# Strassen products from step 6 of a block, with the difference sums on GpSimd

## The chip, the cores and the metric

The kernel runs on one core of a Trainium2 chip. The metric is the device time of one execution in microseconds, the median of several runs. An execution's engines work side by side: TensorE (matmuls, with weight loads that overlap them), VectorE, ScalarE, GpSimd, and SyncE, which here only issues DMA transfers. They wait for each other through semaphores that the program places itself.

## The reference, cut to what matters

There are N = 8192 rows of 256 features, a 0/1 adjacency of 8192 x 8192, and two weight matrices of 128 x 256.

```python
Qn = _cos_normalize(x @ Wq.T)                 # 8192 x 128
Kn = _cos_normalize(x @ Wk.T)
att = softmax(where(adj > 0, Kn @ Qn.T, -9e15), axis=1)
prop = att @ x                                # 8192 x 256
mask = (adj.sum(axis=1) > 0)[:, None]
prop = mask * prop + (1 - mask) * x
out = layernorm(x + 0.5 * prop + 0.5 * x)
```

As the scores are cosines, the kernel needs no running maximum: it takes the exponentials, multiplies them by the adjacency and normalises the rows at the end.

## The kernel before, in words

**Tiling.** The 8192 rows of the result are worked in 16 blocks of 512 rows. Within a block, 32 steps go over the 8192 neighbours, 256 at a time (two tiles of 128). A step has four parts. *Scores*: six matmuls of 512 columns (lines 803 to 805), f16 with a high and a low half of each factor. *Exponentials*: ScalarE takes them from PSUM (line 385); VectorE multiplies them by the mask (line 531); ScalarE rounds them to f16, the high part `ph` (line 380, `high`); VectorE subtracts to get the low part `pl` (line 537, `low`). *Mask*: ScalarE packs the adjacency to bytes (line 374) and, in every odd step, VectorE transposes it (line 522). *Weighted sum*: features times exponentials, accumulated in PSUM over the whole block.

**The weighted sum, plain and Strassen.** With the features' halves `xh` and `xl`, a step needs xh·ph, xh·pl and xl·ph. A plain step (`plain`) does all three with 12 matmuls of 512 columns. In a Strassen step the first two products stay direct (`direct`, eight matmuls), and xl·ph, a 2x2 product of 128 x 256 pieces, is done with Strassen's seven products of 256 columns (`strassen`, line 842) in place of four of 512. The seven need sums of feature pieces (`t_sum`, made once in block 1, lines 550 to 558) and four sums of pieces of `ph`, made for two steps at a time. These stand in `s_sums`: line 575 makes s3 and s1 as one double difference of 1024 columns, then lines 577 and 579 make s2 = a11 - s1 and s4 = a12 - s2, each of 512 columns and each waiting for the sum before it. Steps 0 to `PLAIN` - 1 of a block are plain and the others Strassen, in blocks 1 to 14; blocks 0 and 15 have none. The `ph` tensor holds four steps (`EB`), the sums tensor two pairs.

**Order.** Each engine's queue is written out by hand; an engine works in order. In its step e, TensorE first does the scores of step e, then the direct (or plain) products of step e - 3 (`LAG`), then the Strassen products of step e - 4 (`LAG_S`). Step `PLAIN` + 3 of a block therefore has direct products alone, and step 2 of the next block has two sets of Strassen products. ScalarE does, in step e, the exponentials of e, the rounding of e - 1 and a packing. VectorE does the mask of e, the low half of e - 1, in odd steps a transpose, and then what comes beside: in even steps from `PLAIN` + 2 on the sums of the pair e - 2, e - 1 (`s_sums`), with the last pair's in step 0 of the next block. The results of the block before are finished in the next one: in steps 3 and 4 VectorE adds the Strassen pieces, in 7 it makes row factors, in 9 and 10 row products (line 621), in 10 and 11 row statistics (line 627), and in 13 moments (lines 634 to 642). GpSimd then makes the rows' scale and shift (`rows_std`, lines 339 and 341), and ScalarE normalises the rows in steps 15 and 16 (line 422). In blocks 1 to 15 that is all that GpSimd does; in block 0 it also subtracts features (lines 316 and 323). DMA transfers are issued from SyncE's queue, and from ScalarE's for the weights and the last stores.

TensorE waits ahead of the Strassen products for the last sum of the pair:

```python
pe.wait_ge(s_made, SUMS * (PAIRS * (i - 1) + (m - PLAIN) // 2 + 1))
```

Of the kernel before, what the change touches and what calls it, by code (L numbers as in the profile page):

```python
# [5 lines left out]
FP32, FP16 = mybir.dt.float32, mybir.dt.float16  # L6
INT32, INT8 = mybir.dt.int32, mybir.dt.int8
ALU, ACT, AX = mybir.AluOpType, mybir.ActivationFunctionType, mybir.AxisListType


def adjacency_attention(nc, x, x_t, adj, w_t_q, w_t_k, out):
# [18 lines left out]
    H = w_t_q.shape[1]  # L30
    P = 128
    QUADS, LANES = 4, 32
    TB = 4
    BLOCKS = N // (P * TB)
    ROWS = P * TB
    DH = D // P
    DF = D - 1
    STEP = 2
    STEPS = N // P // STEP
# [6 lines left out]
    LAG_S = 4  # L46
    LAG_0 = 2
    E_ROWS = 6
    PLAIN = 10
    AHEAD = 4  # L50
    EB = 4
    HK = STEP * P
# [13 lines left out]
    with ctx:  # L66
        def sb(name, shape, dt):
            return ctx.enter_context(nc.sbuf_tensor(name, shape, dt))

        def sem(name):  # L70
            return ctx.enter_context(nc.semaphore(name))
# [5 lines left out]
        t_sum = sb("t_sum", [P, STEPS - PLAIN, 4, P], FP16)  # L77
# [12 lines left out]
        xt = sb("xt", [P, 2, DH, TB * P], FP32)  # L90
        ident = sb("ident", [P, P], FP32)
        minus_half = sb("minus_half", [P, TB], FP32)
        w_t = sb("w_t", [P, DH, 2 * H], FP32)
        ss = sb("ss", [P, TB], FP32)
        ss_c = sb("ss_c", [P, TB], FP32)
        rn = sb("rn", [P, TB], FP32)
# [13 lines left out]
        shift = sb("shift", [P, TB], FP32)  # L110


        xs = [x_row[:], y[:]]
        sq = acc_s[:, 0, :]
        qkn = acc_s[:, 1, :]
# [37 lines left out]
        adj_loaded = [sem("adj_loaded0"), sem("adj_loaded1")]  # L153
        k_next = sem("k_next")
        FIN = 5 + 2 * TB + 7
        ADDS, SUMS = 5, 3
        PAIRS = (STEPS - PLAIN) // 2
        adj_packed, mask_ready = sem("adj_packed"), sem("mask_ready")
        scores_ready, exp_done, masked = sem("scores_ready"), sem("exp_done"), sem("masked")
        hi_done, lo_done, av_done = sem("hi_done"), sem("lo_done"), sem("av_done")  # L160
# [11 lines left out]
        def with_loop(eng, start, stop, by, body):  # L172
            with eng.Fori(start // by, stop // by) as i:
                body(i * by)
# [120 lines left out]
        @block.gpsimd  # L295
        def _(pool):
            nc.gpsimd.memset(ident[:], 0.0).then_inc(ident_set, 1)
            pool.wait_ge(ident_set, 1)
            nc.gpsimd.affine_select(out=ident[:], in_=ident[:], compare_op=ALU.not_equal, fill=1.0, base=0,
                                    pattern=[[-1, P]], channel_multiplier=1).then_inc(ident_set, 1)  # L300
            nc.gpsimd.memset(minus_half[:], -0.5).then_inc(const_set, 1)
            nc.gpsimd.memset(half_m[:], 0.0).then_inc(y_free, LOAD)
            nc.gpsimd.memset(xh[:, :, DF:D], 1.0).then_inc(const_set, 1)
            nc.gpsimd.memset(xl[:, :, 1:4:2, P - 1:P], 0.0).then_inc(const_set, 1)
            pool.wait_ge(const_set, 3)

            def inverse_norm(h):
                pool.wait_ge(clamped, h + 1)
                nc.gpsimd.tensor_tensor(rn[:], ss_c[:], minus_half[:], ALU.pow).then_inc(rn_ready, 1)  # L309

            def x_less(h):

                b, t = h // 2, 2 * (h % 2)
                pool.wait_ge(xs_loaded[b % 2], LOAD * (b // 2 + 1))
                two = xs[b % 2][:, t:t + 2, :]
                nc.gpsimd.tensor_tensor(two[:, :, 0:DF], two[:, :, 0:DF], two[:, :, DF:D].to_broadcast([P, 2, DF]),
                                        ALU.subtract).then_inc(x_diff, 1)

            def x_low(h):
                b, t = h // 2, 2 * (h % 2)  # L320
                pool.wait_ge(x_hi, h + 1)
                low = xl[:, h, :, :].rearrange("p (u f) c -> p u (f c)", u=STEP)
                nc.gpsimd.tensor_tensor(low[:, :, 0:DF], xs[b % 2][:, t:t + 2, 0:DF],
                                        xh[:, TB * b + t:TB * b + t + 2, 0:DF], ALU.subtract).then_inc(x_lo, 1)

            for h in range(AHEAD):
                inverse_norm(h)
            for n in range(STEPS):
                x_less(n)
                if n + AHEAD < STEPS:  # L330
                    inverse_norm(n + AHEAD)
                x_low(n)

            def rows_std(i):

                pool.wait_ge(fin, FIN * (i + 1))

                wait(pool, y_done, TB * i)
                nc.gpsimd.tensor_tensor(rstd[:], var_e[:], minus_half[:], ALU.pow).then_inc(pow_done, 1)  # L339
                pool.wait_ge(pow_done, i + 1)  # L340
                nc.gpsimd.tensor_tensor(shift[:], mean[:], rstd[:], ALU.mult).then_inc(rstd_ready, 1)
            rows_std(0)
            with_loop(pool, 1, BLOCKS - 1, 1, rows_std)
            pool.wait_ge(last_var, 1)
            pool.wait_ge(y_done, TB * (BLOCKS - 1))
            nc.gpsimd.tensor_tensor(rstd[:], var_e[:], minus_half[:], ALU.pow).then_inc(last_rstd, 1)
# [148 lines left out]
        def _(dve):  # L495
# [47 lines left out]
            def t_sums(g, k):  # L543

                half = (STEPS - PLAIN) // 2
                b11, b12, b21, b22 = [xl[:, PLAIN + half * g:PLAIN + half * (g + 1), j, :] for j in range(4)]
                t1, t2, t3, t4 = [t_sum[:, half * g:half * (g + 1), j, :] for j in range(4)]
                if k == 0:
                    dve.wait_ge(x_lo, PLAIN + half * (g + 1))
                    nc.vector.tensor_tensor(t1, b12, b11, ALU.subtract).then_inc(t_made, 1)  # L550
                elif k == 1:
                    nc.vector.tensor_tensor(t3, b22, b12, ALU.add).then_inc(t_made, 1)
                elif k == 2:
                    dve.wait_ge(t_made, 4 * g + 1)
                    nc.vector.tensor_tensor(t2, b22, t1, ALU.add).then_inc(t_made, 1)
                else:
                    dve.wait_ge(t_made, 4 * g + 3)
                    nc.vector.tensor_tensor(t4, b21, t2, ALU.subtract).then_inc(t_made, 1)

            def s_sums(i, n, e):  # L560

                made = SUMS * (PAIRS * (i - 1) + (e - 2 - PLAIN) // 2)
                if isinstance(i, int) and i == 1 and e == PLAIN + 2:

                    dve.wait_ge(projected, STEPS)

                dve.wait_ge(av_done, n - 4)
                dve.wait_ge(hi_done, n)
                slot = (e - 2) % EB
                pair = ph[:, slot:slot + 2, :].rearrange("p w (k c) -> p w k c", k=4)  # L570

                a11, a12 = pair[:, :, 0, :], pair[:, :, 2, :]
                s3_s1 = sums[:, slot // 2, :, 0:2, :]
                s1, s2, s4 = [sums[:, slot // 2, :, k, :] for k in (1, 2, 3)]
                nc.vector.tensor_tensor(s3_s1, pair[:, :, 0:2, :], pair[:, :, 1:4:2, :], ALU.subtract).then_inc(s_made, 1)
                dve.wait_ge(s_made, made + 1)
                nc.vector.tensor_tensor(s2, a11, s1, ALU.subtract).then_inc(s_made, 1)
                dve.wait_ge(s_made, made + 2)
                nc.vector.tensor_tensor(s4, a12, s2, ALU.subtract).then_inc(s_made, 1)


# [86 lines left out]
            def turn(i, m0):  # L668
                n0 = STEPS * i + m0
                for s in range(TURN):  # L670
                    n = n0 + s
                    n_c = n0 + s // CHUNK_STEPS * CHUNK_STEPS
                    masks(n, n_c, s)
                    low(n - 1, (s - 1) % EB)
                    if s % CHUNK_STEPS == CHUNK_STEPS - 1 and not (isinstance(n, int) and n == TOTAL - 1):
                        transpose_mask(n_c + CHUNK_STEPS, s // CHUNK_STEPS % 2 ^ 1)
                    e = m0 + s
                    one = isinstance(i, int) and i == 1
                    if e == 0 and not one:
                        s_sums(i - 1, n, STEPS)  # L680
                    if e >= PLAIN + 2 and e % 2 == 0 and not (isinstance(i, int) and i == BLOCKS - 1):
                        s_sums(i, n, e)
                    if one and e < 8:
                        t_sums(e // 4, e % 4)
                    if e in (LAG, LAG + 1) and not one:
                        for k in two(e - LAG):
                            add(i - 1, k)
                    if e == E_ROWS + 1:
                        row_factors(i - 1)
                    if e in (E_ROWS + 3, E_ROWS + 4):  # L690
                        row_prop(i - 1, two(e - E_ROWS - 3))
                    if e in (E_ROWS + 4, E_ROWS + 5):
                        row_stats(i - 1, two(e - E_ROWS - 4))
                    if e == E_ROWS + 7:
                        row_moments(i - 1)
# [314 lines left out]
```

## Time and profile before

| | us |
|---|---|
| median of 3 runs | 2079.34 (2078.23 to 2079.61) |
| the profiled execution's own time | 2078.5 |
| its span, first to last instruction | 2076.7 |
| busy: TensorE | 2050.0 (99%) |
| busy: VectorE | 1776.2 (86%) |
| busy: ScalarE | 1643.1 (79%) |
| busy: GpSimd | 138.6 (7%) |

The busy times are the sums of an engine's instructions over the span. Successive matmuls overlap in the records: a matmul of 512 columns is listed at 379 ns, while the starts of two lie some 0.22 us apart, so a step's length is read from one start to a later start of the same kind. VectorE's instructions too start slightly before the one ahead of them ends. The granted TensorE clock was 0.998 of full speed (2.4 GHz) over the span.

### The profile page before, as it was taken

What the parts mean: (1) busy time and instruction counts of PE and PEld (TensorE: products, weight loads), DVE (VectorE), ACT (ScalarE), POOL (GpSimd) and SP (SyncE); (2) the same over time, 40 slices, a digit from 0 to 9 for tenths busy, and PEclk for the clock granted to TensorE, in tenths of its full rate; (3) what the DMA queues carried; (4) which work ended last, traced back from release to release, by engine and by line L of the source; (5) the groups of instructions that cost most, each with busy time, mean ns of one, the idle gap of its engine ahead of it and who ended that gap; (6) DMA issues with size and microseconds to landing.
All of it is one profiled execution on the core that took longest, in us unless ns stands there. A gap on an engine that the chain in (4) does not pass through costs nothing.

```text
span 2076.7 us, 34260 instructions
## 1 busy us (share of the span) xinstructions
PE 2050.0 (99%) x10652; PEld 1068.4 (51%) x10652; DVE 1776.2 (86%) x2305; ACT 1643.1 (79%) x1863; POOL 138.6 (7%) x137
## 2 busy tenths in 40 slices
PE   7999999999999999999999999999999999999997
PEld 4555455454555545455554545555454554545543
DVE  6888898988889888888988889898888988888875
ACT  6777887878788787878878788787878878787874
POOL 4445000000000000000000000000000000000000
PEclk9999999999999999999999999999999999999999
DMA  8777776766767667576766767676676766667672
GB/s 191 193 195 180 147 165 138 159 145 128 166 137 163 133 150 156 128 165 136 166 134 131 164 137 165 127 167 141 133 162 134 167 135 151 144 138 166 127 162 51
DMA packets 557403, 310.21 MB, mean 149 GB/s; under 512 B 20272, under 2 KB 545584, under 8 KB 557360
## 3 DMA queue, kind: packets, MB, share of 16 engines
q1 hardware_dynamic: 556624, 309.15, 69.1%
q10 hardware_dynamic: 736, 0.52, 0.1%
q8 instruction: 23, 0.38, 0.1%
q14 instruction: 20, 0.16, 0.0%
HBM read 297.53 MB, written 12.06 MB: 149 GB/s over the span
## 4 chain that ended last, share of the span: by engine, by line
PE 90%; issue 4%; DVE 2%; DMA 1%; POOL 1%; ACT 1%; SPq 1%; POOLq 0%; ACTq 0%; DVEq 0%
PE acc L864 13%; PE acc L866 13%; PE acc L842 11%; PE sc L805 10%; PE sc L804 10%; PE sc L803 10%; PE acc L880 6%; PE acc L884 6%; PE acc L882 6%; PE acc L778 2%; DVE ex L531 1%; PE acc L824 1%; PE acc L823 1%; PE acc L822 1%; POOL rn L309 1%
## 5 line engine op out<-in xcount | busy, mean ns | idle before, releaser
L531 DVE SCALAR_TENSOR_TENSOR ex<-mask,ex 128x1024 f32<-128x1024 int8 x512 | 645.9, 1262 | 226.2 <-ACT ex L385 222.3
L385 ACT ACTIVATE ex<-sc 128x1024 f32<-128x1024 f32 x512 | 523.6, 1023 | 373.6 <-PE sc L805 371.8
L537 DVE TENSOR_TENSOR pl<-ex,ph 128x1024 f16<-128x1024 f32 x512 | 624.1, 1219 | 9.4 <-ACT ph L380 9.3
L374 ACT ACTIVATE packed<-raw 128x1024 int8<-128x1024 int32 x512 | 541.8, 1058 | 1.9 <-DMA raw<-adj 1.9
L380 ACT CAST ph<-ex 128x1024 f16<-128x1024 f32 x512 | 531.4, 1038 | 0.4 <-DVE ex L531 0.4
L866 PE MATMUL acc<-pl,xh 128*128 128x512 f16 x1232 | 466.9, 379 | 0.0
L864 PE MATMUL acc<-ph,xh 128*128 128x512 f16 x1232 | 466.9, 379 | 0.0
L803 PE MATMUL sc<-kk,qh 128*128 (+1 forms) x1024 | 388.1, 379 | 0.0
L804 PE MATMUL sc<-kk,qh 128*128 (+1 forms) x1024 | 388.1, 379 | 0.0
L805 PE MATMUL sc<-kk,ql 128*128 (+1 forms) x1024 | 388.1, 379 | 0.0
L880 PE MATMUL acc<-ph,xh 128*128 128x512 f16 x684 | 259.2, 379 | 2.1 <-ACT acc_s L391 2.1
L882 PE MATMUL acc<-pl,xh 128*128 128x512 f16 x684 | 259.2, 379 | 0.0
L884 PE MATMUL acc<-ph,xl 128*128 128x512 f16 x684 | 259.2, 379 | 0.0
L864 PEld LDWEIGHTS acc<-ph,xh 128*128 128x128 f16 x1232 | 120.5, 98 | 145.4
L866 PEld LDWEIGHTS acc<-pl,xh 128*128 128x128 f16 x1232 | 120.5, 98 | 145.4
L522 DVE STREAM_TRANSPOSE mask<-packed 128x512 int32<-128x512 int32 x256 | 180.1, 703 | 0.8 <-ACT packed L374 0.8
L842 PE MATMUL acc<-ph,xl 128*128 128x256 f16 x616 | 167.9, 273 | 0.0
L805 PEld LDWEIGHTS sc<-kk,ql 128*128 128x128 f16 x1024 | 100.2, 98 | 120.8
L842 PE MATMUL acc<-xt,t_sum 128*128 128x256 f16 x924 | 151.2, 273 | 0.0
L339 POOL TENSOR_TENSOR rstd<-var_e,minus_half 128x4 f32<-128x4 f32 x15 | 29.1, 1942 | 1745.5 <-DVE var_e L642 1745.5
L804 PEld LDWEIGHTS sc<-kk,qh 128*128 128x128 f16 x1024 | 100.2, 98 | 86.3
L803 PEld LDWEIGHTS sc<-kk,qh 128*128 128x128 f16 x1024 | 100.2, 98 | 86.2 <-DVE kk L516 0.2
(108 smaller groups left out, 1671.7 us busy)
## 6 DMA issues: line engine op xcount, KB each, us to landing
raw<-adj SPq DMA_DIRECT2D x1024, 256.0 KB, 4.5
x_row<-x SPq DMA_DIRECT2D x96, 128.0 KB, 3.7
xt<-x_t SPq DMA_DIRECT2D x15, 512.0 KB, 5.8
out<-y SPq DMA_DIRECT2D x60, 128.0 KB, 3.9
y<-x SPq DMA_DIRECT2D x32, 128.0 KB, 2.6
k_split<-acc_s SPq DMA_DIRECT2D x14, 256.0 KB, 5.2
kk<-k_split SPq DMA_DIRECT2D x14, 256.0 KB, 4.1
xt<-x_t SPq DMA_DIRECT2D x2, 256.0 KB, 4.2
```

The costliest lines, as they stand in the source:

```text
L374: nc.scalar.activation(packed[:, slot, g * part:g * (part + 1), :], raw[slot][:, g * part:g * (part + 1), :], ACT.Sign).then_inc(adj_packe ...
L380: nc.scalar.copy(ph[:, slot, :], ex[:, slot, :]).then_inc(hi_done, 1)
L385: nc.scalar.activation(ex[:, s % EB, :], sc[:, (s + 1) % 2].rearrange("p a n -> p (a n)"), ACT.Exp, scale=1.0 / SCALE ** 2).then_inc(exp_d ...
L531: nc.vector.scalar_tensor_tensor(both, mask[:, slot, :, STEP * pair:STEP * (pair + 1)].rearrange("p n a -> p a n"), 0.0, both, ALU.is_gt, ...
L537: nc.vector.tensor_tensor(pl[:, slot, :], ex[:, slot, :], ph[:, slot, :], ALU.subtract)\
L803: nc.tensor.matmul(place, q_hi, k_hi, start=True, stop=False)
L804: nc.tensor.matmul(place, q_hi, k_lo, start=False, stop=False)
L805: last = nc.tensor.matmul(place, q_lo, k_hi, start=False, stop=True)
L842: return nc.tensor.matmul(place, features, exps, start=start, stop=last_step, skip_group_check=True)
L864: nc.tensor.matmul(acc[:, f, :], x_hi_f, ph[:, slot, cols], start=False, stop=False, skip_group_check=True)
L866: nc.tensor.matmul(acc[:, f, :], x_hi_f, pl[:, slot, cols], start=False, stop=False, skip_group_check=True)
L880: nc.tensor.matmul(acc[:, f, :], x_hi_f, ph[:, slot, cols], start=(m == 0 and u == 0), stop=False, skip_group_check=True)
```

## The change

`PLAIN` falls from 10 to 6, so that steps 6 to 9 of blocks 1 to 14 become Strassen steps and the sums of a block go from 11 pairs to 13. The double difference (s3 and s1) goes to GpSimd's queue, in the even step where VectorE had it; a new semaphore `s_first` tells that it is there. VectorE makes s2 and s4 in the odd step after, behind mask, low half and transpose. GpSimd's `rows_std` of the block before stands between its differences of steps 14 and 16. `t_sum` grows by four steps, and the weights `w_t` of the projections, which had a tensor of their own, are put into its last two steps; VectorE waits for the end of the projections before it writes there.

```diff
-    PLAIN = 10
+    PLAIN = 6
-        w_t = sb("w_t", [P, DH, 2 * H], FP32)
+        w_t = t_sum[:, STEPS - PLAIN - 2:STEPS - PLAIN].rearrange("p e k c -> p (e k c)").bitcast(FP32)\
+                   .rearrange("p (h n) -> p h n", h=DH)
-        ADDS, SUMS = 5, 3
+        ADDS, SUMS = 5, 2
+        s_first = sem("s_first")
...
-            rows_std(0)
-            with_loop(pool, 1, BLOCKS - 1, 1, rows_std)
+
+            def s_sums(i, e):
+
+                n = STEPS * i + e
+                if isinstance(i, int) and i == 1 and e == PLAIN + 2:
+
+                    pool.wait_ge(projected, STEPS)
+
+                pool.wait_ge(av_done, n - 4)
+                pool.wait_ge(hi_done, n)
+                slot = (e - 2) % EB
+
+                pair = ph[:, slot:slot + 2, :].rearrange("p w (k c) -> p w k c", k=4)
+                nc.gpsimd.tensor_tensor(sums[:, slot // 2, :, 0:2, :], pair[:, :, 0:2, :], pair[:, :, 1:4:2, :],
+                                        ALU.subtract).then_inc(s_first, 1)
+
+            def whole(i):
+
+                for e in range(PLAIN + 2, 16, 2):
+                    s_sums(i, e)
+                rows_std(i - 1)
+                for e in range(16, STEPS + 2, 2):
+                    s_sums(i, e)
+            whole(1)
+            with_loop(pool, 2, BLOCKS - 1, 1, whole)
+            rows_std(BLOCKS - 2)
...
                 if k == 0:
+
+                    dve.wait_ge(projected, STEPS)
                     dve.wait_ge(x_lo, PLAIN + half * (g + 1))
...
-            def s_sums(i, n, e):
...
-                dve.wait_ge(av_done, n - 4)
-                dve.wait_ge(hi_done, n)
+            def s_sums(i, e):
+
+                pairs = PAIRS * (i - 1) + (e - 2 - PLAIN) // 2
+                dve.wait_ge(s_first, pairs + 1)
                 slot = (e - 2) % EB
...
-                nc.vector.tensor_tensor(s3_s1, pair[:, :, 0:2, :], pair[:, :, 1:4:2, :], ALU.subtract).then_inc(s_made, 1)
-                dve.wait_ge(s_made, made + 1)
                 nc.vector.tensor_tensor(s2, a11, s1, ALU.subtract).then_inc(s_made, 1)
-                dve.wait_ge(s_made, made + 2)
+                dve.wait_ge(s_made, SUMS * pairs + 1)
                 nc.vector.tensor_tensor(s4, a12, s2, ALU.subtract).then_inc(s_made, 1)
...
-                    if e == 0 and not one:
-                        s_sums(i - 1, n, STEPS)
-                    if e >= PLAIN + 2 and e % 2 == 0 and not (isinstance(i, int) and i == BLOCKS - 1):
-                        s_sums(i, n, e)
+                    if e == 1 and not one:
+                        s_sums(i - 1, STEPS)
+                    if e >= PLAIN + 3 and e % 2 == 1 and not (isinstance(i, int) and i == BLOCKS - 1):
+                        s_sums(i, e - 1)
```

## Rows read from the trace of the kernel before

**Rows 1.** The page's span, and its busy time (share of the span) and instructions by engine

```profile
span 2076.7 us, 34260 instructions
PE 2050.0 (99%) x10652; PEld 1068.4 (51%) x10652; DVE 1776.2 (86%) x2305; ACT 1643.1 (79%) x1863; POOL 138.6 (7%) x137
```

**Rows 2.** Waits: engine, tile, line <- whom: us in total, times, longest

```profile
ACT ex L385 <- PE sc L805: 371.8, 448, 1.9
...
PE acc L880 <- ACT acc_s L391: 2.1, 1, 2.1
```

**Rows 3.** Timeline, ScalarE and one weight load: start, length, engine, line, [idle before]

```profile
984.07 1.02 ACT L385 ACTIVATE ex<-sc 128x1024 f32<-128x1024 f32 x1 [0.18 <-PE sc L805]
...
999.61 1.02 ACT L385 ACTIVATE ex<-sc 128x1024 f32<-128x1024 f32 x1 [0.97 <-PE sc L805]
...
1002.63 1.02 ACT L385 ACTIVATE ex<-sc 128x1024 f32<-128x1024 f32 x1
1003.55 1.04 ACT L380 CAST ph<-ex 128x1024 f16<-128x1024 f32 x1
...
1006.42 1.02 ACT L385 ACTIVATE ex<-sc 128x1024 f32<-128x1024 f32 x1 [0.87 <-PE sc L805]
...
1011.51 0.10 PEld L842 LDWEIGHTS acc<-ph,xl 128*128 128x128 f16 x1
...
1078.42 1.02 ACT L385 ACTIVATE ex<-sc 128x1024 f32<-128x1024 f32 x1 [0.87 <-PE sc L805]
```

**Rows 4.** Timeline of VectorE, steps 9 to 15 of one block

```profile
985.12 1.22 DVE L531 SCALAR_TENSOR_TENSOR ex<-mask,ex 128x1024 f32<-128x1024 int8 x1 [1.53 <-ACT ex L385]
...
991.29 0.87 DVE L621 SCALAR_TENSOR_TENSOR y<-acc_s,r_half,y 128x255 f32<-128x255 f32 x2
992.19 0.75 DVE L627 BATCH_NORM_STATS2 stats<-y 128x6 f32<-128x256 f32 x2
992.89 1.22 DVE L531 SCALAR_TENSOR_TENSOR ex<-mask,ex 128x1024 f32<-128x1024 int8 x1
...
1000.66 1.22 DVE L531 SCALAR_TENSOR_TENSOR ex<-mask,ex 128x1024 f32<-128x1024 int8 x1
...
1003.57 0.12 DVE L634 TENSOR_TENSOR mean<-stats 128x4 f32<-128x4 f32 x1
...
1004.39 1.22 DVE L531 SCALAR_TENSOR_TENSOR ex<-mask,ex 128x1024 f32<-128x1024 int8 x1
...
1006.67 0.68 DVE L575 TENSOR_TENSOR xt<-ph 128x1024 f16<-128x1024 f16 x1
1007.38 0.42 DVE L577 TENSOR_TENSOR xt<-ph,xt 128x512 f16<-128x512 f16 x1
...
1008.19 1.22 DVE L531 SCALAR_TENSOR_TENSOR ex<-mask,ex 128x1024 f32<-128x1024 int8 x1
```

**Rows 5.** Timeline of VectorE and GpSimd in block 0, two places

```profile
100.31 1.16 POOL L323 TENSOR_TENSOR xl<-x_row,xh 128x510 f16<-128x510 f32 x1
...
100.99 0.41 DVE L514 TENSOR_TENSOR ql<-acc,qh 128x256 f16<-128x256 f32 x1
...
198.71 1.37 DVE L531 SCALAR_TENSOR_TENSOR ex<-mask,ex 128x1024 f32<-128x1024 int8 x1
...
198.96 2.01 POOL L316 TENSOR_TENSOR x_row<-x_row 128x510 f32<-128x510 f32 x1
...
200.00 2.05 DVE L537 TENSOR_TENSOR pl<-ex,ph 128x1024 f16<-128x1024 f32 x1
...
201.97 0.70 DVE L522 STREAM_TRANSPOSE mask<-packed 128x512 int32<-128x512 int32 x1
```

**Rows 6.** Groups of instructions by line: count, busy us, mean ns, idle before

```profile
L323 POOL TENSOR_TENSOR xl<-y,xh 128x510 f16<-128x510 f32 x10 | 11.6, 1159 | 0.0
L316 POOL TENSOR_TENSOR x_row<-x_row 128x510 f32<-128x510 f32 x11 | 11.4, 1038 | 0.0
...
L341 POOL TENSOR_TENSOR shift<-mean,rstd 128x4 f32<-128x4 f32 x15 | 3.7, 249 | 1.2
```

More of the change, by code:

```diff
@@ L558, in t_sums @@
                     nc.vector.tensor_tensor(t4, b21, t2, ALU.subtract).then_inc(t_made, 1)
-            def s_sums(i, n, e):
-                made = SUMS * (PAIRS * (i - 1) + (e - 2 - PLAIN) // 2)
-                if isinstance(i, int) and i == 1 and e == PLAIN + 2:
-                    dve.wait_ge(projected, STEPS)
-                dve.wait_ge(av_done, n - 4)
-                dve.wait_ge(hi_done, n)
+            def s_sums(i, e):
+                pairs = PAIRS * (i - 1) + (e - 2 - PLAIN) // 2
+                dve.wait_ge(s_first, pairs + 1)
                 slot = (e - 2) % EB
@@ L572, in s_sums @@
                 a11, a12 = pair[:, :, 0, :], pair[:, :, 2, :]
-                s3_s1 = sums[:, slot // 2, :, 0:2, :]
                 s1, s2, s4 = [sums[:, slot // 2, :, k, :] for k in (1, 2, 3)]
-                nc.vector.tensor_tensor(s3_s1, pair[:, :, 0:2, :], pair[:, :, 1:4:2, :], ALU.subtract).then_inc(s_made, 1)
-                dve.wait_ge(s_made, made + 1)
                 nc.vector.tensor_tensor(s2, a11, s1, ALU.subtract).then_inc(s_made, 1)
-                dve.wait_ge(s_made, made + 2)
+                dve.wait_ge(s_made, SUMS * pairs + 1)
                 nc.vector.tensor_tensor(s4, a12, s2, ALU.subtract).then_inc(s_made, 1)
```

## Prediction, made before the changed kernel was run

> **What bounds the kernel now.** I read the page's busy times first: TensorE is busy for 99% of the span, VectorE for 86%, ScalarE for 79%, GpSimd for 7% [rows 1]. Then the table of waits: ScalarE's exponentials wait 371.8 us for score products, while the longest wait that any matmul past block 0 shows is 2.1 us, once [rows 2]. So from block 1 on TensorE sets the pace and the other engines follow it. Next, the timeline of ScalarE, which gives the length of a step, since each exponential starts as its scores end: 3.88 us in a plain step (984.07 to 999.61 are steps 9 to 12), 3.02 us in the one step that has direct products alone (999.61 to 1002.63, step 13), 3.79 us in a Strassen step (20 steps from 1002.63 to 1078.42) [rows 3]. Then VectorE's timeline, for what it does in a pair of steps [rows 4], and block 0, the one place where GpSimd works beside VectorE [rows 5].
>
> **What the change removes from TensorE.** Steps 6 to 9 of each of the 14 blocks 1 to 14 turn from plain to Strassen: 4 x (3.88 - 3.79) = 0.4 us a block, 5 us in all [rows 3]. That is the whole gain. It is kept only if the sums are made in time.
>
> **What VectorE does in a pair of steps.** In an odd step mask, low half and mask transpose take 2.91 us from start to start (1000.66 to 1003.57); in an even one mask and low half take 2.28 (1004.39 to 1006.67); the double difference 0.71, the other two sums 0.81 together [rows 4]. A pair took 6.71 of TensorE's 7.58 us. The change takes the 0.71 off, leaving 6.00, and TensorE now waits for the last sum a step later: it comes at the end of the odd step, behind mask, low half and transpose.
>
> **The price of a difference on GpSimd.** No row shows it (1024 columns, f16 from f16). The nearest rows are its subtractions over 510 columns: 1.04 us with f32 throughout, 1.16 with one f16 input and f16 output [rows 6]. Scaled by 1024/510 they give 2.09 and 2.33 us; I take 2.2, between the two nearest rows. Below: if 0.25 us (its 4-column product [rows 6]) is a fixed part, 0.25 + 2 x 0.79 = 1.84. Above: if the second f16 input adds as much as the first f16 change did, 2 x 1.28 = 2.57.
>
> By a figure of the Trainium skill, "GPSIMD Engine Reference", section 3.1 (4497 ns for an f32 addition over 2048 columns), an estimate would be 2.25 us, and the sum below would end at 2220.
>
> **Whether it lies beside VectorE's work.** Block 0 says no. The mask that starts at 198.71 in block 0 ends at 200.08; GpSimd's subtraction, issued at 198.96, ends only at 200.97 (2.01 us, against 1.04 alone); the low half issued at 200.00 then takes until 202.05 (2.05 us) and the next operation follows at 201.97 instead of 201.14, 0.83 later than one low half (1.14) after 200.00 [rows 4 to 6]. They take turns, whole instructions at a time, and whoever asked first goes first. Put between two such instructions, GpSimd's 1.04 us cost VectorE 0.83, so 2.2 us cost 1.99. GpSimd asks when the odd step's exponentials are rounded, about 0.9 us after the even step's exponential ends (1003.65 to 1004.59 [rows 3]), while that step's mask runs (1.22 us long [rows 4]); so it goes in ahead of the low half. A pair on VectorE: 6.00 + 1.99 = 8.0 us, against 7.58 on TensorE.
>
> One kind of VectorE work escapes this: at 100.99 a subtraction with one input in PSUM took 0.41 us in the middle of GpSimd's 100.31 to 101.47 [rows 5]. A mask transpose has one input too, so a GpSimd difference that fell beside it would cost VectorE less; that is the rival "beside the transposes" below. The Trainium skill states it as a rule ("SBUF — State Buffer", "Who interferes with whom"): a VectorE instruction with at most one input in SBUF, outside the two-port modes, does not contend with GpSimd. By that rule, the trace agrees for the subtraction, and no row shows it for a transpose.
>
> **Row work that now falls among the sums.** With sums from step 9, the row work of the block before lies between them in VectorE's queue: at steps 9 and 10 two row products each (0.90), at 10 and 11 two row statistics each (0.70), at 13 the moments (0.82) [rows 4]: 4.0 us. Before, the first sums came at step 12, so only the moments did.
>
> **Sum for a block**, from the start of step 8's mask to the last sum of step 33 (step 1 of the next block). VectorE: 13 pairs x 8.0 + 4.0 + 0.1 (the last sum in full) = 108.1 us, busy throughout. TensorE at its own pace: the exponential of step 33 starts 3.88 + 3.02 + 23 x 3.79 = 94.1 us after that of step 8; the weights of the Strassen product that needs the last sum are loaded 5.1 us after that (1006.42 to 1011.51), and the mask starts 1.05 after its exponential (984.07 to 985.12) [rows 3, 4]: 98.1 us. TensorE is therefore 10.0 us late per block, minus the 0.4 gained: 9.6 x 14 = 135 us. In steps 2 to 8 there are no sums and VectorE idles anyway, so each block starts afresh. The profiled execution took 2078.5 us (span 2076.7 [rows 1]), 0.8 below the median of the runs; 2078.5 + 135 = 2213 us.
>
> **Edits that I cost at nothing.** The weights' new place inside the feature sums' tensor and VectorE's wait for the projections: block 0 is long past them. The feature sums, eight instructions once, are 256 columns longer: at 0.71 us for 1024 [rows 4] at most 1.4 us in all, in steps where VectorE idles. VectorE's wait for GpSimd's difference has the two sums, the row work and the next mask queued behind it, but the difference ends before the even step's low half, some 4 us earlier. GpSimd's two row operations now stand behind the difference of step 14, and ScalarE's row normalisation waits for them at step 15, with the next exponential behind it: 0 to 1 us a block, against which a GpSimd difference that falls beside a transpose or row statistics saves up to 0.7; I take 0 for both, and 14 us each way for the range. SP's queue keeps its order.
>
> **Rivals.**
> *A short difference (1.84 us).* A pair costs 7.63, hardly over 7.58; what stays is row work and the tighter first sums: 13 x 7.63 + 4.1 = 103.3, and 103.3 - 98.1 - 0.4 = 4.8 us a block, 2146 us. For it: a fixed part is plain in the 4-column row. Against: the f16 row is dearer than the f32 one.
> *A long difference (2.57 us).* 8.36 a pair: 14.3 a block, 2279 us.
> *Beside the transposes.* If VectorE runs late enough that GpSimd starts during the odd step's transpose (0.70 us at 201.97 [rows 5]), up to that is saved. I see it for the three pairs that the row work makes late: 3 x 0.70 x 14 = 29, so 2184 us; in steady pairs the rounding ends just after the last sum. In all 13 pairs it would be 127 us, so 2086.
> *No turns.* If f16 operands do not exclude each other, VectorE's pair is 6.00 and only row work decides. Counted from the start of step 8's exponential, step 9's last sum ends at 3.88 + 1.05 + 2.91 + 0.88 = 8.7 us and is needed at 3.88 + 5.1 less the 0.77 of Strassen products that step 9 lacks, 8.2; step 11's ends at 8.65 + 0.90 + 2.28 + 1.60 + 3.79 = 17.2 and is needed at 3.88 + 3.02 + 3.79 + 0.5 + 5.1 = 16.3: 0.5 + 0.9 - 0.4 = 1.0 a block, 2093 us. Against: both VectorE instructions with two SBUF inputs that meet GpSimd in [rows 5] waited.
> *Faster.* GpSimd takes no turn from VectorE, and VectorE stands 1.4 us further ahead of TensorE at step 11 than I reckon, so that every sum is there when asked for: the 5 us stay, 2073 us. It decides from the point where both lags (0.5 and 0.9) are under 0.4 together. For it: VectorE is 14% idle. Against: the idle time lies in other steps.
>
> **How the numbers follow.** The forecast's mechanism, turns and row work with a difference of 2.0 to 2.5 us, 0.62 (2180 to 2265); short difference 0.13; long 0.06; beside the transposes 0.08; no turns 0.05; faster 0.06. The range 2130 to 2270 leaves out the two fastest, most of the long one and the transposes' far end: some 2 in 10. What can be told from no change here is about 0.2%, 4 us: faster 0.06, same 0.02, slower 0.92.
>
> **What would show it.** In the profile after: GpSimd's differences of 2.2 us where nothing holds them, longer where a mask does; low halves of even steps at about 3.1 instead of 1.22 us; TensorE waiting before the first Strassen product of each pair for VectorE's last sum, 0.4 us in late pairs and more around steps 9 to 12; VectorE without idle time from step 8 of a block to step 1 of the next; a Strassen pair of 8.0 us. The prediction is wrong if low halves keep 1.22 us, if the difference is under 1.8 us, or if the block grows by less than 4 us.

## The result, and the profile after

The changed kernel takes 2220.57 us (median of 4 runs, 2219.55 to 2220.78) against 2078.89 before: a ratio of 1.068, 95% interval 1.0667 to 1.0692. The forecast was 2213 us, 135 us more than before; measured are 142. The sum came so near partly by luck: two errors in it nearly cancelled, as the experiments show below.

The page of the changed kernel, busy time by engine; it answers to [rows 1]:

```profile
span 2218.7 us, 34798 instructions
PE 2114.3 (95%) x10820; PEld 1083.8 (49%) x10820; DVE 2018.4 (91%) x2207; ACT 1646.7 (74%) x1863; POOL 616.3 (28%) x319
```

The groups of the same page that answer to lines 537, 575 and 531 before (count, busy us, mean ns, idle before), under that of line 537 itself, from the kernel before:

```profile
L537 DVE TENSOR_TENSOR pl<-ex,ph 128x1024 f16<-128x1024 f32 x512 | 624.1, 1219 | 9.4 <-ACT ph L380 9.3
...
L563 DVE TENSOR_TENSOR pl<-ex,ph 128x1024 f16<-128x1024 f32 x512 | 921.0, 1799 | 9.3 <-ACT ph L406 9.3
L357 POOL TENSOR_TENSOR xt<-ph 128x1024 f16<-128x1024 f16 x182 | 478.0, 2626 | 1356.6 <-ACT ph L406 1356.6
L557 DVE SCALAR_TENSOR_TENSOR ex<-mask,ex 128x1024 f32<-128x1024 int8 x512 | 668.0, 1305 | 130.6 <-ACT ex L411 128.6
```

VectorE does less than before (2207 instructions against 2305) and is busy for 242 us longer. The low half has grown from a mean of 1219 ns to 1799: 512 x 0.58 = 297 us. The table of waits of the changed kernel (engine, line, whom: us in total, times, longest) shows who pays; it answers to [rows 2]:

```profile
ACT ex L411 <- PE sc L824: 493.0, 448, 6.3
PEld acc L861 <- DVE xt L598: 145.7, 154, 4.5
...
PE acc L861 <- DVE xt L598: 66.6, 40, 4.1
```

Before, no Strassen product waited for a sum in any block. Now TensorE and its weight loads wait for the last sum (line 598), up to 4.5 us at a time. (A load stands ahead of its matmul, so the two rows overlap and aren't added.)

**A late pair.** VectorE's and GpSimd's timelines in steps 16 and 17 of a block, which answer to [rows 4] and [rows 5]:

```profile
1080.04 1.22 DVE L557 SCALAR_TENSOR_TENSOR ex<-mask,ex 128x1024 f32<-128x1024 int8 x1
1081.17 3.15 DVE L563 TENSOR_TENSOR pl<-ex,ph 128x1024 f16<-128x1024 f32 x1
1084.25 1.21 DVE L557 SCALAR_TENSOR_TENSOR ex<-mask,ex 128x1024 f32<-128x1024 int8 x1
...
1087.90 1.22 DVE L557 SCALAR_TENSOR_TENSOR ex<-mask,ex 128x1024 f32<-128x1024 int8 x1
```

```profile
1080.73 2.51 POOL L357 TENSOR_TENSOR xt<-ph 128x1024 f16<-128x1024 f16 x1 [3.07 <-ACT ph L406]
```

GpSimd is released at 1080.73 while the mask (1080.04 to 1081.26) runs. It finishes at 1083.24, 1.98 us after the mask; the low half, issued at 1081.17, ends at 1084.32, 1.08 after GpSimd. So the low half takes 3.15 instead of 1.22 us: 1.93 us lost. From mask to mask the pair takes 7.86 us.

**Around step 12.** VectorE's and GpSimd's timelines at step 11, in a pair with row work, and the mask of step 13:

```profile
1059.14 0.70 DVE L548 STREAM_TRANSPOSE mask<-packed 128x512 int32<-128x512 int32 x1
1059.77 1.93 DVE L596 TENSOR_TENSOR xt<-ph,xt 128x512 f16<-128x512 f16 x1
1061.74 0.42 DVE L598 TENSOR_TENSOR xt<-ph,xt 128x512 f16<-128x512 f16 x1
...
1067.55 1.23 DVE L557 SCALAR_TENSOR_TENSOR ex<-mask,ex 128x1024 f32<-128x1024 int8 x1 [2.46 <-ACT ex L411]
```

```profile
1059.30 2.12 POOL L357 TENSOR_TENSOR xt<-ph 128x1024 f16<-128x1024 f16 x1 [6.13 <-ACT ph L406]
```

VectorE is late here, so the difference of the *next* pair gets ahead of the two sums that TensorE is waiting for: s2 takes 1.93 us instead of 0.38. TensorE's timeline at the same place, and the windows (length; busy us and count of PE, PEld, DVE, ACT, POOL; granted clock; DMA):

```profile
1057.89 0.38 PE L885 MATMUL acc<-pl,xh 128*128 128x512 f16 x1
1062.22 0.39 PE L861 MATMUL acc<-ph,xl 128*128 128x256 f16 x1 [3.95 <-DVE xt L598]
...
1063.69 0.63 PE L822 MATMUL sc<-kk,qh 128*128 x1
1064.11 0.63 PE L823 MATMUL sc<-kk,qh 128*128 x1
```

```profile
1058.00:1062.00 4.00, 0.27 (x2) 0.00 (x0) 3.96 (x5) 2.00 (x2) 2.12 (x1) 0.90 1.03 231
...
1062.22:1067.95 5.73, 5.73 (x17) 2.54 (x18) 3.27 (x5) 1.46 (x2) 0.00 (x0) 0.50 0.08 13
```

TensorE issued nothing for 4.1 us (1057.89 + 0.22 to 1062.22). It then worked for 5.73 us at a granted clock of 0.50, the 1.2 GHz level: two score matmuls start 0.42 us apart instead of 0.22. The 7 Strassen products, 6 scores and 4 direct products of that stretch take 0.76 + 1.29 + 0.86 = 2.9 us at full clock, so 2.8 us are lost. VectorE, all caught up, then waits 2.46 us for an exponential. Such a stretch at half clock stands at this place in each of the 14 blocks, in block 1 about half as long.

**The account of a block.** ScalarE's exponentials in the changed kernel, steps 2, 8, 12, 13 and 17 of the block and steps 33 to 35 (34 is step 2 of the next block), answer to [rows 3]:

```profile
1016.12 1.02 ACT L411 ACTIVATE ex<-sc 128x1024 f32<-128x1024 f32 x1 [0.87 <-PE sc L824]
...
1041.39 1.02 ACT L411 ACTIVATE ex<-sc 128x1024 f32<-128x1024 f32 x1 [0.97 <-PE sc L824]
...
1056.58 1.02 ACT L411 ACTIVATE ex<-sc 128x1024 f32<-128x1024 f32 x1 [0.24 <-PE sc L824]
1066.49 1.02 ACT L411 ACTIVATE ex<-sc 128x1024 f32<-128x1024 f32 x1 [6.31 <-PE sc L824]
...
1082.49 1.01 ACT L411 ACTIVATE ex<-sc 128x1024 f32<-128x1024 f32 x1
...
1145.38 1.02 ACT L411 ACTIVATE ex<-sc 128x1024 f32<-128x1024 f32 x1 [1.16 <-PE sc L824]
1149.17 1.02 ACT L411 ACTIVATE ex<-sc 128x1024 f32<-128x1024 f32 x1 [0.87 <-PE sc L824]
1154.15 1.02 ACT L411 ACTIVATE ex<-sc 128x1024 f32<-128x1024 f32 x1 [0.77 <-PE sc L824]
```

TensorE's own pace, by the steps of [rows 3], gives 18.3 us from step 8 to 13; it took 25.1. The 6.8 too many are a wait of 0.7 in step 10, the 4.1 in step 12 and 2.0 of the lost clock. The other 0.8 of the clock falls in step 13. From step 17 to 33 eight pairs take 62.9 us instead of 60.6: 0.28 each, 2.3 in all, and step 34 waits 0.5 once more. Sum: 0.7 + 4.1 + 2.8 + 2.3 + 0.5 = 10.4 us, less the 0.4 gained, is 10.0 a block or 140 us in 14 blocks, of the 142 measured. From step 2 to the next step 2 this block takes 133.05 us (1016.12 to 1149.17).

### The profile page after: what moved, and what is told of

The parts are those of the page before. It is cut to its first block, busy times and chain, and to the rows that moved or that the text cites. A ratio compares the mean times of both kernels' runs of the same rounds, so it can differ in the third digit from the quotient of the medians.

```text
span 2218.7 us, 34798 instructions
## 1 busy us (share of the span) xinstructions
PE 2114.3 (95%) x10820; PEld 1083.8 (49%) x10820; DVE 2018.4 (91%) x2207; ACT 1646.7 (74%) x1863; POOL 616.3 (28%) x319
## 4 chain that ended last, share of the span: by engine, by line
PE 45%; DVE 20%; issue 17%; ACT 16%; DMA 1%; DVEq 1%; POOL 0%; ACTq 0%; SPq 0%; POOLq 0%
ACT ph L406 7%; PE acc L861 7%; ACT packed L400 7%; PE sc L824 6%; PE sc L823 6%; PE sc L822 6%; DVE mask L548 5%; DVE pl L563 4%; PE acc L899 4%; PE acc L901 4%; PE acc L903 4%; DVE ex L557 3%; DVE xt L596 3%; DVE xt L598 3%; PE acc L797 3%
## 5 line engine op out<-in xcount | busy, mean ns | idle before, releaser
L563 DVE TENSOR_TENSOR pl<-ex,ph 128x1024 f16<-128x1024 f32 x512 | 921.0, 1799 | 9.3 <-ACT ph L406 9.3
L357 POOL TENSOR_TENSOR xt<-ph 128x1024 f16<-128x1024 f16 x182 | 478.0, 2626 | 1356.6 <-ACT ph L406 1356.6
L557 DVE SCALAR_TENSOR_TENSOR ex<-mask,ex 128x1024 f32<-128x1024 int8 x512 | 668.0, 1305 | 130.6 <-ACT ex L411 128.6
L861 PE MATMUL acc<-ph,xl 128*128 128x256 f16 x728 | 203.5, 280 | 80.2 <-DVE xt L598 66.6
L883 PEld LDWEIGHTS acc<-ph,xh 128*128 128x128 f16 x1456 | 144.3, 99 | 178.7 <-issue 12.0
L885 PEld LDWEIGHTS acc<-pl,xh 128*128 128x128 f16 x1456 | 144.1, 99 | 177.7 <-issue 10.1
L861 PE MATMUL acc<-xt,t_sum 128*128 128x256 f16 x1092 | 183.6, 278 | 0.0
L903 PE MATMUL acc<-ph,xl 128*128 128x512 f16 x460 | 175.0, 380 | 0.0
L861 PEld LDWEIGHTS acc<-ph,xl 128*128 128x128 f16 x728 | 71.6, 98 | 187.2 <-DVE xt L598 145.7
L823 PEld LDWEIGHTS sc<-kk,qh 128*128 128x128 f16 x1024 | 101.7, 99 | 83.6 <-issue 4.1
```

Of the source, the lines that this page charges most:

```text
L357: nc.gpsimd.tensor_tensor(sums[:, slot // 2, :, 0:2, :], pair[:, :, 0:2, :], pair[:, :, 1:4:2, :], ALU.subtract).then_inc(s_first, 1)
L557: nc.vector.scalar_tensor_tensor(both, mask[:, slot, :, STEP * pair:STEP * (pair + 1)].rearrange("p n a -> p a n"), 0.0, both, ALU.is_gt, ...
L563: nc.vector.tensor_tensor(pl[:, slot, :], ex[:, slot, :], ph[:, slot, :], ALU.subtract)\
L823: nc.tensor.matmul(place, q_hi, k_lo, start=False, stop=False)
L861: return nc.tensor.matmul(place, features, exps, start=start, stop=last_step, skip_group_check=True)
L883: nc.tensor.matmul(acc[:, f, :], x_hi_f, ph[:, slot, cols], start=False, stop=False, skip_group_check=True)
```

## Experiments

Three things might have cost the time: GpSimd's reads taking turns with VectorE's (the forecast's theory), the two sums coming a step later, and row work among the sums. The first runs take these apart; the later ones turn to the step 12 stretch, and to the place and size of the difference. All ratios are to the kernel before the change, measured again beside them: 2079.1 us for e1 to e4 and 2079.6 for e5 to e9.

**Strassen from step 6, all sums on VectorE (e1).** The kernel before with the two edits that make room, `PLAIN` and the weights' place; nothing on GpSimd.

```diff
-    PLAIN = 10
+    PLAIN = 6
-        w_t = sb("w_t", [P, DH, 2 * H], FP32)
+        w_t = t_sum[:, STEPS - PLAIN - 2:STEPS - PLAIN].rearrange("p e k c -> p (e k c)").bitcast(FP32)\
+                   .rearrange("p (h n) -> p h n", h=DH)
```

> Strassen from step 6, but all three sums on VectorE in the even step, as before; GpSimd makes none. Theory (GpSimd's turns cost the time, more Strassen steps do not): TensorE keeps its 0.38 us a block, 14 x 0.38 = 5 us, so about 2073 to 2074 us, no wait of a Strassen product for a sum past block 1. The sums come with 3.47 us to spare on time and VectorE gets at most some 2.4 us late through the row work of steps 9 to 11. Rival (it is the row work among the sums that costs, GpSimd or not): TensorE waits a few us a block around steps 10 to 12, 2100 us or more.

Measured: 2073.26 us, ratio 0.9971 (0.996 to 0.9982). This is faster than both kernels, by 0.3% against the one before. Its groups and its table of waits:

```profile
L578 DVE TENSOR_TENSOR xt<-ph 128x1024 f16<-128x1024 f16 x182 | 124.5, 684 | 0.0
```

```profile
ACT ex L386 <- PE sc L808: 367.9, 447, 1.9
```

There is no row in which a Strassen product waits for a sum. The four more Strassen steps are worth what the forecast gave them, 5.8 us measured against 5, and VectorE had room for 13 double differences at 0.68 us.

**Sums a step later, still on VectorE (e9).** VectorE makes the difference in the even step and the other two in the odd one.

```diff
...
+                    if e >= PLAIN + 2 and e % 2 == 0 and not (isinstance(i, int) and i == BLOCKS - 1):
+                        first_sums(i, n, e)
...
```

`first_sums` is the double difference, now on VectorE.

> No GpSimd: VectorE makes the difference in the even step and the other two sums in the odd step after, Strassen from step 6. It shows what the step later costs by itself. A pair needs 6.6 us, so steady pairs fit; with the row work the last sums of steps 9 and 11 end 0.5 and 1.7 us after TensorE needs them: 1.8 us a block over the 0.38 gained, 2104 us (2090 to 2112). Rival (the step later is harmless, as VectorE is idle for 14%): 2073 us, as with all sums in the even step.

Measured: 2096.84 us, ratio 1.0082 (1.0065 to 1.0099). TensorE's waits for a sum:

```profile
PE acc L852 <- DVE xt L585: 17.9, 27, 1.1
```

27 matmul waits in 14 blocks, two in nearly each and 1.1 us at most: the row steps alone. From the exponential of step 8 to that of step 13 a block takes 19.9 us, against 18.3 in e1; from step 17 to 33 both take 60.6. The step later costs some 23 us against e1.

**GpSimd without its reads (e3).** GpSimd does a 4-column operation and then writes zeros in place of the difference (s3 and s1 are left out).

```diff
...
-                nc.gpsimd.tensor_tensor(sums[:, slot // 2, :, 0:2, :], pair[:, :, 0:2, :], pair[:, :, 1:4:2, :],
-                                        ALU.subtract).then_inc(s_first, 1)
+                nc.gpsimd.tensor_tensor(tiny[:], minus_half[:], minus_half[:], ALU.subtract).then_inc(s_first, 1)
+                nc.gpsimd.memset(sums[:, slot // 2, :, 0:2, :], 0.0).then_inc(s_first, 1)
...
```

> The changed kernel, but GpSimd writes zeros in place of the differences after a 4-column operation: it reads nothing of size (the differences are left out, so the sums are wrong in value). Everything else, the step later and the row work too, stays. Theory of turns: low halves go back to 1.22 us, a pair needs 5.92 us on VectorE, and what is left are the waits of steps 10 and 12, 0.5 + 0.9 us a block less the 0.38 gained: 2093 us (2080 to 2105). Rival (the sums are late because they come a step later): still over 2180 us. Rival (GpSimd's writes take turns with VectorE too): low halves stay long by the length of the write.

Measured: 2088.97 us, ratio 1.0052 (1.0036 to 1.0067). Two of its groups:

```profile
L566 DVE TENSOR_TENSOR pl<-ex,ph 128x1024 f16<-128x1024 f32 x512 | 625.4, 1221 | 9.4 <-ACT ph L409 9.3
L361 POOL MEMSET xt<- 128x1024 f16 x182 | 172.3, 946 | 0.0
```

The low halves are back at 1221 ns though GpSimd writes the same 1024 columns at the same place in the queue. Of the 142 us, 132 (2220.6 - 2089.0) go with the reads, with all that follows from them. The Trainium skill has it so ("SBUF — State Buffer", "Who interferes with whom"): a VectorE instruction with two inputs in SBUF contends with a GpSimd instruction that reads SBUF, not with one that only writes it; the trace agrees.

**GpSimd's difference with 11 pairs (e2).** The changed kernel with `PLAIN` at 10, so that no pair meets the row products.

```diff
-    PLAIN = 6
+    PLAIN = 10
```

> The changed kernel with PLAIN back at 10: GpSimd makes the differences, VectorE the other two sums a step later, but only 11 pairs and none among the row products. Theory of turns: 11 x 7.86 + 0.9 = 87.4 us on VectorE against 83.0 on TensorE (3.88 + 3.02 + 19 x 3.79 + 5.09 - 1.05): 4.4 us a block, 2078.5 + 62 = 2141 us, low halves of even steps still 3.15 us, and no fall of the granted clock, as no wait is long. Rival (row work between the sums makes the loss): under 2090 us.

Measured: 2144.71 us, ratio 1.0312 (1.0296 to 1.0328). Its groups have the low half at a mean of 1745 ns and its longest wait for a sum is 1.4 us:

```profile
PEld acc L861 <- DVE xt L598: 98.5, 140, 1.4
```

The move to GpSimd alone, without a step more of Strassen and without row products in the way, costs 66 us. The other 76 come with the two pairs more, which lie in the row steps, and with what follows there.

**No cut-in (e4).** GpSimd waits until the last sum of the pair before is made.

```diff
                 pool.wait_ge(hi_done, n)
+                if not (isinstance(i, int) and i == 1 and e == PLAIN + 2):
+                    pool.wait_ge(s_made, SUMS * (PAIRS * (i - 1) + (e - 2 - PLAIN) // 2))
```

> The changed kernel, but GpSimd starts a pair's difference only when VectorE has made the last sum of the pair before, so that it cannot go ahead of sums that TensorE waits for (it did at step 11: s2 took 1.93 us). Theory (the cut-in made the wait of step 12 so long, 4.1 us, that the granted clock fell to half for some 5.7 us, which cost 2.8 us of TensorE and 2.5 us of VectorE's idle time a block): the wait falls to about 2.6 us, and if the clock then holds, 14 x 2 to 2.5 = 28 to 35 us come back, 2185 to 2195 us. Rival (VectorE's total sets the time, the order does not matter): 2215 to 2230 us, since the 0.5 us that the difference saved beside a transpose are lost.

Measured: 2184.45 us, ratio 1.0505 (1.0489 to 1.0521), 36 us less than the changed kernel. Its table of waits, and the windows around step 12 of one block:

```profile
PE acc L863 <- DVE xt L600: 56.0, 58, 2.4
```

```profile
1040.00:1044.00 4.00, 3.06 (x15) 1.16 (x12) 3.97 (x8) 3.19 (x5) 0.00 (x0) 1.00 0.26 75
1044.00:1048.00 4.00, 2.54 (x16) 1.52 (x17) 3.96 (x7) 1.24 (x3) 2.12 (x1) 1.00 1.00 188
```

The longest wait of a matmul fell from 4.1 to 2.4 us, and the clock stays at 1.00 in this block. Windows of 5 us over blocks 1 to 14 show it below full in 6 of the 14, against all 14 of the changed kernel. From step 2 to step 2 this block takes 130.32 us, against 133.05:

```profile
1000.89 1.02 ACT L413 ACTIVATE ex<-sc 128x1024 f32<-128x1024 f32 x1 [0.87 <-PE sc L826]
...
1131.21 1.02 ACT L413 ACTIVATE ex<-sc 128x1024 f32<-128x1024 f32 x1 [0.87 <-PE sc L826]
```

Block 1 aside, the blocks at full clock take 130.1 to 130.4 us and the six others 130.4 to 131.1, so the falls that are left cost some 2 us in all.

**Filling the wait (e5).** TensorE does 16 matmuls with zero weights ahead of the long wait.

```diff
...
+                        if e == PLAIN + 6:
...
+                            for w in range(16):
+                                nc.tensor.matmul(acc[:, w % 2, :], zero_w[:], ph[:, (e - LAG) % EB, 0:ROWS], start=False,
+                                                 stop=False, skip_group_check=True)
```

> The changed kernel with 16 extra matmuls of 512 columns with zero weights (they add zero to the accumulators) ahead of TensorE's long wait in step 12 of a block: 16 x 0.216 = 3.45 of the 4.1 us of idle time are filled, the sums come no sooner. Theory (the fall of the granted clock behind the wait is a cost of its own): the clock holds, the 2.8 us that TensorE lost at half clock and VectorE's 2.5 us of idle time at step 13 go, 14 x 2.5 = 35 us less, about 2186 us (2180 to 2195). Rival (VectorE sets the pace, so the clock is of no account): 2215 to 2225 us.

Measured: 2190.7 us, ratio 1.0536 (1.0519 to 1.0554), 30 us less than the changed kernel, by doing more work. TensorE's timeline at the place:

```profile
1044.96 3.62 PE L996 MATMUL acc<-ph,zero_w 128*128 128x512 f16 x16
1049.07 0.28 PE L863 MATMUL acc<-ph,xl 128*128 128x256 f16 x1 [0.49 <-DVE xt L600]
```

In no 5 us window of blocks 1 to 14 does the clock fall. So the fall behind the wait had a price of its own, some 2.1 us a block net: from step 2 to step 2 a block now takes 130.97 us.

```profile
1002.96 1.02 ACT L413 ACTIVATE ex<-sc 128x1024 f32<-128x1024 f32 x1 [0.87 <-PE sc L826]
...
1133.93 1.02 ACT L413 ACTIVATE ex<-sc 128x1024 f32<-128x1024 f32 x1 [0.87 <-PE sc L826]
```

The gains of e4 and e5 are had at the same stretch, and no run has both edits, so they are not added.

**After the low half (e6).** GpSimd waits for the even step's low half, so that its difference falls into VectorE's idle time.

```diff
                 pool.wait_ge(hi_done, n)
+                pool.wait_ge(lo_done, n)
```

> The changed kernel, but GpSimd waits until VectorE has made the even step's low half, so that its difference lies where VectorE was idle before the change. Theory of turns: a pair needs the same sum on VectorE, 7.86 us, now with the next mask at 3.1 us in place of the low half; as GpSimd can no longer go ahead of the sums at step 11, the wait of step 12 shrinks as it did without the cut-in: 2180 to 2200 us. Rival (VectorE's idle time takes the difference in, the loss came of where GpSimd stepped in): under 2120 us.

Measured: 2246.77 us, ratio 1.0805 (1.0787 to 1.0823): worse than the changed kernel, and outside both expectations. VectorE's and GpSimd's timelines in a late pair:

```profile
1098.66 1.22 DVE L558 SCALAR_TENSOR_TENSOR ex<-mask,ex 128x1024 f32<-128x1024 int8 x1
1099.79 1.22 DVE L564 TENSOR_TENSOR pl<-ex,ph 128x1024 f16<-128x1024 f32 x1
1102.12 2.24 DVE L558 SCALAR_TENSOR_TENSOR ex<-mask,ex 128x1024 f32<-128x1024 int8 x1 [1.11 <-ACT ex L412]
...
1106.80 1.22 DVE L558 SCALAR_TENSOR_TENSOR ex<-mask,ex 128x1024 f32<-128x1024 int8 x1
```

```profile
1101.15 2.13 POOL L358 TENSOR_TENSOR xt<-ph 128x1024 f16<-128x1024 f16 x1 [6.01 <-DVE pl L564]
```

The pair takes 8.14 us, 0.28 more than in the changed kernel. The difference does lie in idle time, but it pushes the mask behind it on, and now it is dearer. Released by the low half it starts 0.14 us after that one's end (1101.01) and takes its full 2.13: 2.27 us. In the changed kernel it already stood waiting when the mask ended and was done 1.98 us later. If all 13 pairs pay it, 0.28 x 13 x 14 = 51 us lift the expected 2190 to 2241, most of the miss. The clock has no visible part in the rest: it is below full in 7 of the 14 blocks, and block 1 aside these take 134.8 to 135.0 us from step 2 to step 2, the others 135.0 to 135.1. But ScalarE now waits for the rows' shift in every block, 31.6 us in all against 0.3 in the changed kernel, as GpSimd's row operations stand behind the later difference:

```profile
ACT y L449 <- POOL shift L343: 31.6, 14, 2.5
```

In this block the pair from the mask of step 14 to that of step 16, where ScalarE waits, takes 8.97 us (1081.53 to 1090.50) instead of 8.14. That is 0.8 us a block, or some 12 us, an estimate from this block.

**Half the difference (e8).** GpSimd makes s1 alone; VectorE makes s3 in the odd step.

```diff
...
-                nc.gpsimd.tensor_tensor(sums[:, slot // 2, :, 0:2, :], pair[:, :, 0:2, :], pair[:, :, 1:4:2, :],
+                nc.gpsimd.tensor_tensor(sums[:, slot // 2, :, 1, :], pair[:, :, 1, :], pair[:, :, 3, :],
...
+                nc.vector.tensor_tensor(sums[:, slot // 2, :, 0, :], a11, pair[:, :, 1, :], ALU.subtract).then_inc(s_made, 1)
```

> GpSimd makes s1 alone (512 columns), VectorE makes s3 beside the other two sums in the odd step (one more of 0.41 us). Theory of turns: GpSimd's 1.06 us cost 0.85, a pair needs 5.92 + 0.85 + 0.41 = 7.2 us, under TensorE's 7.58; the even pairs' waits go and what is left is row work: waits of about 0.9 at step 10, 2.2 at step 12 and 1 after, less 0.38: 3.7 us a block, 2131 us (2110 to 2145). Rival (a GpSimd instruction that reads costs the same whatever its length): 2180 us or more.

Measured: 2126.37 us, ratio 1.0226 (1.0209 to 1.0243). Two rows of its waits and one of its groups:

```profile
PEld acc L862 <- DVE xt L599: 50.9, 41, 3.1
PE acc L862 <- DVE xt L599: 40.8, 27, 2.6
```

```profile
L563 DVE TENSOR_TENSOR pl<-ex,ph 128x1024 f16<-128x1024 f32 x512 | 771.8, 1507 | 9.3 <-ACT ph L406 9.3
```

The price goes with the length: the low half's mean rose by 0.29 us over all 512 steps, half of the 0.58 of the whole difference. With a pair under TensorE's 7.58 us the steady pairs no longer make TensorE late: weight loads wait for the last sum 41 times instead of 154, some three times a block, and from step 17 to 33 a block takes 60.65 us, TensorE's own pace.

## Why the prediction was right, and where it was not

*TensorE's gain, 0.4 us a block:* right; e1 has it alone and undisturbed.

*GpSimd's difference, 2.2 us, costing VectorE 1.99:* measured 2.12 us where nothing held it and 1.93 on the low half. By the estimate from the Trainium skill's "GPSIMD Engine Reference" (section 3.1) it would have been 2.25; the measurement decides, 2.12 for f16. The rivals of a short (1.84) and a long (2.57) difference fall with it.

*Turns, with GpSimd going ahead of the low half:* right in 11 of a block's 13 pairs (3.15 us, forecast as "about 3.1"); in the pair of step 10 it went ahead of the mask, at the same price, and in that of step 12 ahead of s2, of which below. e3 shows that it is the reads that hold VectorE up, and the rivals "no turns" and "faster" fall. The 2093 us that "no turns" would have given stood on waits of 0.5 and 0.9 us in the row steps, and e3, which takes the turns away, gave 2089.

*A pair on VectorE, 8.0 us:* mis-sized. It was 7.86: the turn took 0.06 less, and the operations without it 5.93 instead of 6.00. Most of that is s2: behind the difference on its own engine it took a mean of 425 ns (before, and again in e1), without it 382 (e3, and in e9). I had carried the first price over. Over 13 pairs that is 1.8 us a block, 25 us too much.

*Row work, with VectorE never idle from step 8 to 33:* this step failed, in two places. I counted a difference that GpSimd starts beside a transpose as a saving only. At step 11 it does run beside the transpose, which keeps its 0.70 us, but then it stands ahead of s2, for which TensorE waits; e4 gives that back. And I had TensorE resume at full clock. After its wait of 4.1 us the clock was at half for 5.7 us, which let VectorE go idle for 2.5 us; e5 shows the price. The two are not independent: without the cut-in the wait is shorter and the clock falls in fewer blocks. Their 30 to 36 us are what the sum had left out, and they hide the 25 us too much for the pairs. VectorE's stretch, forecast at 108.1 us, took 108.6 in the block shown (1042.44 to 1151.05), with shorter pairs and 2.5 us of idle time in it. That is luck: with the pair at 7.86 us and these two steps left as they were, the sum would have ended near 2188, 33 us short.

*Edits at nothing:* GpSimd's row operations behind the difference of step 14 cost nothing to speak of: ScalarE waited 0.3 us for the shift in the changed kernel, over all blocks together. The rival "beside the transposes" came true once a block, at step 11, and with the other sign.

*How the cut-in and the clock share the loss:* a block of e5, at full clock with the cut-in, is 2.1 us shorter than one of the changed kernel, and a block of e4 at full clock 2.7 us. So some 2.1 of the 2.7 us a block come by way of the clock and 0.6 net from the rest of the cut-in; this is an estimate, as no run has both edits. Not settled is why e4's clock fell in just those 6 blocks.

## What to carry to other kernels

An idle engine isn't free room: before work goes to GpSimd, look in the trace for a place where it read beside VectorE and see whether a VectorE instruction with two SBUF inputs there is longer than elsewhere by GpSimd's whole length; if so, add the work to VectorE's own sum. An operation moved later in an engine's queue pays for all that now stands ahead of it: here the step later alone turned a gain of 6 us into a loss of 17. And when a sum over several steps comes out near the measured time, read each of its terms in the trace, as two may be wrong with opposite signs.

## What the runs showed of the hardware that was not expected

- After 4.1 us without a matmul, TensorE worked at a granted clock of 0.50 (1.2 GHz) for 5.7 us, and the clock fell at this place in every one of 14 blocks; 16 matmuls with zero weights there (e5) kept it at 1.00. In e4, whose longest such wait is 2.4 us, it fell in 6 blocks of 14.
- A GpSimd subtraction that already stands waiting when VectorE's instruction ends is done 1.98 us later; one that is released at that end by a semaphore, 2.27 (e6).
- A zero write of 1024 f16 columns by GpSimd took 0.95 us and left VectorE's low halves at a mean of 1221 ns (e3), where the subtraction, which reads as well, cost them 1.93 us each.
